# A two-layer graph-attention block on eight cores: W times a on TensorE, masked scores written back into PSUM, and new orders on every engine

## The chip, the cores and the metric

One Trainium2 chip, all 8 NeuronCores. Each core runs the same program on its own eighth of the batch and no data goes between cores. The metric is device time in microseconds of the slowest core; less is better. PE is TensorE (PEld its weight loads), DVE is VectorE, ACT is ScalarE, POOL is GpSimd, SP is SyncE, which only issues DMAs here.

## The reference, cut to what matters

x is (64, 128, 256): a core has 8 units of 128 tokens by 256 channels. adj is a 128x128 mask, shared by all units.

```
h  = relu(layernorm(x))
hw = h @ W                                   # W 256x256
s1, s2 = hw @ a[:256], hw @ a[256:]          # the kernel: h @ (W @ a1), h @ (W @ a2)
e  = leaky_relu(s1[:, None] + s2[None, :], 0.2) * adj
x  = x + elu(softmax(e) @ hw + beta * hw)
h  = relu(layernorm(x))
q, k, v = h @ w_qkv                          # 8 heads of 32
p  = softmax(where(adj == 0, -inf, q @ k.T / sqrt(32)))
o  = (p @ v) @ w_proj + b_proj
x  = x + o + layernorm(o) * gamma + beta_ln
```

## The kernel before, in words

Everything stays in SBUF from one load of x to one store per unit. A unit is 128 tokens on the partitions, two units are a group. The order of work is written out by hand, one list of calls for each engine (PE from L467, ACT from L747, DVE from L1026, POOL from L1278, and the stores of SP from L295), and the `turns(...)` tables at L27 to L97 turn each list into semaphore values. Engines take their lists strictly in order, so a call that waits holds everything behind it.

First layer, for each unit u. DVE: `layer_stats(0, u)`, `layer_moments`, `centred(u)` (x less its mean, L903). PE: `z_turn(0, u)` (two 128x128 transposes, L332). ACT: `h_copy` (relu out of the bank, L678). PE: `gat_product(u)` (L338): hw with two more columns, D and D+1, for s1 and s2. These columns of the weights `wx` are W times a. Before the change they are made on DVE by `w_times_a(i)` (L852): PE spreads one half of a over all partitions with a one-row matmul (`spread_a`, L320), and DVE multiplies and sums W's rows with it, four instructions of 128x256 in all. Units 0 and 1 have their columns of W first (`gat_product_without_sums`) and the two s-columns later (`gat_sums`), which wait for `wa_ready`. Then `hw_copy` (ACT), `s2_turn` (PE, L357), `leaky` (ACT, L695), `e0_masked` (DVE, L923), `p0_exp` and `p0_scale` (ACT, L701 and L707), `p0_turn` (PE), `p0_t_copy` (DVE, adds beta on the diagonal), `att0` (PE, L365), `h_exp` (ACT), `elu_low` and `elu_high` (DVE), giving x1. `spread_beta` (PE, L324) waits for the load of beta and stands ahead of the first product.

Second layer, for each unit or group: statistics on DVE, `norm` on POOL or DVE, `z_turn(1, u)`, `h_high` (ACT) and `h_low` (DVE): h in two parts. `q_product`, `k_product`, `v_product` of a group are 12 matmuls each (L312), copied out by ACT or DVE. `wq_high` (ACT) and `wq_low` (POOL or DVE, L1223) split the weights in two parts.

The part around the scores: `scores(u)` (PE, L415) are 16 matmuls into the banks 0 to 3, which are `score[0]` and `score[1]`, two banks each and half of the heads each. `maxima(u, s)` (DVE, L976) takes one half: four fused instructions of 128x128 that add the mask, write the sum to `masked[u % 2]` in SBUF and give the row's minimum (the scores are negated). `p_exp(u, s)` (ACT, L733) reads `masked` and writes `p`, four instructions with the row sum, each followed by a read of the accumulator. The next `scores` may overwrite the banks when both `maxima` of the unit before are done; `masked` is there twice, so that `maxima(u)` waits for `p_exp(u - 2)`. Then `p_turn` (PE, L423), `p_t_copy` (ACT L741 or DVE), `av` (PE, L440), `inverse`, `inv_spread`, `inv_turn`, `inv_copy`, `normalise` (L1004), `proj` (PE, L459), `layer_stats(2, u)`, `centre`, `residual` (DVE), `add_eps`, `inverse_std` (L1248), `scale_y` (L1271) and `add_residual` (POOL), and the store. Unit 7 has its last step, `result(7)` (L1023), on DVE.

`keep_warm(bank, n)` puts n matmuls of 128x512 bf16 without use on PE (L465), so that it doesn't stand still. There are 15 of them, all in the first 20 us.

Units don't come in their number's order. Before, the second layer's scores go 1, 0, 2, 3, 4, 5, 6, 7, and the last of PE's list is `inv_turn(7)`, `av(6)`, `av(7)`, `proj(6)`, `proj(7)`.

## Time and profile before

| what | us |
|---|---|
| median of 3 runs (86.74 to 87.34) | 86.78 |
| the profiled execution's own time | 86.88 |
| its span on the slowest core, first to last instruction | 85.1 |
| spans of cores 0 to 7 | 82.2, 83.4, 83.0, 84.6, 83.2, 85.1, 82.3, 84.0 |
| busy on that core: PE, DVE, ACT, POOL | 76.2, 64.8, 59.5, 39.4 |

The span is what the trace shows; 1.78 us of the execution's time lie around it. A row of the chain gives start, length and what ran; a row of the timeline gives start, length, engine, line and operation. Where instructions of one engine overlap at their ends, their price is the distance from one start to the next, which is shorter than the length of one.

### The profile page before, as it was taken

The page shows a single profiled execution, that of the slowest core. Times are in us where ns is not written, and L with a number is a line of the kernel's source. Part 1 is how long each engine was busy: PE and PEld are TensorE (multiplying, and loading weights), DVE is VectorE, ACT ScalarE, POOL GpSimd, SP SyncE. Part 2 cuts the span into 40 slices and gives each one's busy share as a digit, 9 for nine tenths or more (in the row PEclk, how much of TensorE's full clock was granted, in tenths as well). Part 3 has the DMA queues.
Part 4 walks back from the last instruction along what each step waited for, and adds up shares of the span by engine and source line. Part 5 has one row for each costly group of instructions (what it writes and reads, how often), then busy time and mean ns, then how long its engine had stood idle before and what let it go on. Part 6 is the DMA issues. An engine that isn't in the chain of part 4 may idle for free.

```text
span 85.1 us, 2093 instructions; the slowest of 8 cores (82.2 to 85.1 us)
## 1 busy us (share of the span) xinstructions
PE 76.2 (90%) x645; PEld 59.7 (70%) x645; DVE 64.8 (76%) x306; ACT 59.5 (70%) x223; POOL 39.4 (46%) x85
## 2 busy tenths in 40 slices
PE   4995999899999799999999999999999999999300
PEld 1442777668665688899979887878997876978100
DVE  3421960698999899799999897999569999746960
ACT  0321021998999999589899999899997888980000
POOL 5230340044364848994202950091730279747850
PEclk9999999999999999999999999999999999999995
DMA  1799714850000000000000000001010000310103
GB/s 31 164 250 260 250 62 141 73 33 4 0 0 4 0 8 0 0 0 0 8 0 0 8 0 0 8 0 65 0 58 11 0 0 4 126 66 0 62 0 123
DMA packets 3523, 3.87 MB, mean 46 GB/s; under 512 B 309, under 2 KB 3255, under 8 KB 3512
## 3 DMA queue, kind: packets, MB, share of 16 engines
q1 hardware_dynamic: 2548, 2.36, 11.9%
q10 hardware_dynamic: 964, 1.38, 5.3%
q8 instruction: 5, 0.08, 0.4%
q14 instruction: 6, 0.05, 0.2%
HBM read 2.69 MB, written 1.05 MB: 44 GB/s over the span
## 4 chain that ended last, share of the span: by engine, by line
PE 78%; DMA 7%; ACT 4%; POOL 2%; DVE 2%; ACTq 2%; issue 1%; POOLq 0%
PE bank L312 21%; PE bank L338 9%; PE bank L423 9%; PE bank L459 7%; DMA beta_row<-in_L_gnn_beta_dram 7%; PE score L415 6%; PE bank L440 5%; PE bank L332 4%; PE bank L365 3%; PE bank L465 3%; PE bank L451 3%; PE bank L357 1%; PE bank L456 1%; POOL rstd L1248 1%; ACT wq_hi L668 1%
## 5 line engine op out<-in xcount | busy, mean ns | idle before, releaser
L733 ACT ACTIVATE p<-masked,neg_max 128x128 f32<-128x128 f32 x64 | 24.9, 396 | 1.0 <-DVE neg_max L976 1.0
L1235 POOL TENSOR_TENSOR var_eps<-moments,eps 128x1 f32<-128x1 f32 (+1 forms) x18 | 3.8, 212 | 29.9 <-DVE moments L897 29.8
L976 DVE CUSTOM_DVE_ANT_0 masked<-score,mask_add 128x128 f32<-128x128 f32 x64 | 14.4, 284 | 0.3 <-PE score L415 0.3
L733 ACT ACTIVATION_READ_ACCUMULATOR p<-masked,neg_max 128x1 f32 x64 | 12.4, 194 | 0.0
L1248 POOL TENSOR_TENSOR rstd<-var_eps,minus_half 128x1 f32<-128x1 f32 (+1 forms) x18 | 10.9, 604 | 1.3
L338 PE MATMUL bank<-wx,h 128*128 128x258 f32 (+2 forms) x40 | 11.2, 416 | 0.2 <-ACT h L678 0.2
L338 PEld LDWEIGHTS bank<-wx,h 128*128 128x128 f32 x40 | 8.3, 233 | 1.9 <-ACT h L678 0.6
L312 PE MATMUL bank<-h_hi,wq_lo 128*128 128x256 f32 x32 | 9.4, 293 | 0.0
L312 PE MATMUL bank<-h_lo,wq_hi 128*128 128x256 f32 x32 | 9.0, 281 | 0.0
L423 PE MATMUL bank<-ident,p 128*128 128x128 f32 x64 | 9.0, 276 | 0.0
L312 PE MATMUL bank<-h_hi,wq_hi 128*128 128x256 f32 x32 | 9.0, 281 | 0.0
L741 ACT ACTIVATE p_t<-bank 128x512 f32<-128x512 f32 x13 | 7.4, 595 | 2.1 <-PE bank L423 2.1
L465 PE MATMUL bank<-warm 128*128 128x512 bf16 x15 | 7.2, 546 | 1.4 <-DVE warm L1026 1.2
L459 PE MATMUL bank<-wp,inv_t 128*128 128x256 f32 x32 | 8.2, 379 | 0.0
L423 PEld LDWEIGHTS bank<-ident,p 128*128 128x128 f32 x64 | 7.2, 141 | 1.0 <-DVE inv_t L996 0.2
L678 ACT ACTIVATE h<-bank 128x256 f32<-128x256 f32 x7 | 2.7, 382 | 7.0 <-PE bank L332 7.0
L312 PEld LDWEIGHTS bank<-h_hi,wq_lo 128*128 128x128 f32 x32 | 6.0, 188 | 0.5 <-issue 0.3
L312 PEld LDWEIGHTS bank<-h_lo,wq_hi 128*128 128x128 f32 x32 | 6.0, 188 | 0.0
L312 PEld LDWEIGHTS bank<-h_hi,wq_hi 128*128 128x128 f32 x32 | 6.0, 188 | 0.0
L332 PE MATMUL bank<-ident,z 128*128 128x128 f32 x30 | 6.0, 294 | 0.0
L415 PE MATMUL score<-k,q 32*128 32x128 f32 x128 | 5.8, 295 | 0.0
L459 PEld LDWEIGHTS bank<-wp,inv_t 128*128 128x128 f32 x32 | 5.5, 190 | 0.5
(104 smaller groups left out, 191.4 us busy)
## 6 DMA issues: line engine op xcount, KB each, us to landing
out_dram<-exp_h SPq DMA_DIRECT2D x8, 128.0 KB, 1.8
wq<-in_L_gnn_w_qkv_dram ACTq DMA_DIRECT2D x1, 768.0 KB, 9.1
xs<-in_x_dram SPq DMA_DIRECT2D x2, 256.0 KB, 6.4
xs<-in_x_dram SPq DMA_DIRECT2D x2, 128.0 KB, 3.3
wx<-in_L_gnn_W_dram ACTq DMA_DIRECT2D x1, 256.0 KB, 4.6
xs<-in_x_dram ACTq DMA_DIRECT2D x1, 256.0 KB, 7.6
wp<-in_L_gnn_w_proj_dram SPq DMA_DIRECT2D x1, 256.0 KB, 2.9
lnb<-in_L_gnn_ln_beta_dram SPq DMA_DIRECT2D x1, 128.0 KB, 4.3
```

Source lines behind the costliest of these rows:

```text
L312: mm = pe.matmul(dst, lhs(i, c), rhs(j, c), start=(n == 0), stop=(n == 3 * C - 1))
L332: mm = pe.transpose(bk[Z_BANK[k][u]][:, c * N:(c + 1) * N], z[u][:, c * P:(c + 1) * P], ident[:, :])
L338: mm = pe.matmul(bk[HW_BANK[u]][:, first:last], h[g][:, c, b * N:(b + 1) * N], wx[:, c, first:last], start=(c == 0), stop=(c == C - 1))
L415: mm = pe.matmul(bk[j][:, c * N:(c + 1) * N], q[g][rows, c, tok], k[g][rows, c, tok], start=True, stop=True)
L423: mm = pe.transpose(dst[:, i, :], p[u % NP][:, s * HC + i, :], ident[:, :])
L440: mm = pe.matmul(bk[AV_BANK[u]][j * HD:(j + 1) * HD, c * N:(c + 1) * N], v[g][:, b, hh * HD:(hh + 1) * HD], p_t[u % NP][:, j * C + c, :], ...
L459: mm = pe.matmul(dst, o_t[u][:, c * N:(c + 1) * N], wp[:, c, :], start=False, stop=(c == C - 1))
L465: pe.matmul(bk[bank][:, :], warm[:, 0:P], warm[:, :], start=True, stop=True)
L733: ins = act.activation(p[u % NP][:, at, :], masked[u % 2][:, at, :], ACT.Exp, scale=-1.0, bias=neg_max[u][:, s, j, c:c + 1], accum_out=sum ...
L741: act.activation(p_t[u % NP][:, s * HC:(s + 1) * HC, :], heads(bk[PT_BANK[u, s]])[:, :, :], ACT.Copy).then_inc(p_t_act, 1)
L976: ins = dve.tensor_tensor_reduce(masked[u % 2][:, s * HC + j * C + c, :], src[:, j, c, :], mask_add[:, :], 1.0, HIGHEST, ALU.add, ALU.min, ...
L1248: pool.tensor_tensor(rstd[k][g][:, cols], var_eps[k][g][:, cols], minus_half[:, cols], ALU.pow).then_inc(rstd_ready[k], 1)
```

## The change

- W times a goes to TensorE. a is loaded as two rows (`a_sb`), and turned (`a_turn`, two small transposes; copied out by DVE, `a_copy`). W is turned by four 128x128 transposes (`w_turn`) and copied out by ACT (`w_t_copy`, 128x512). `w_times_a` is then four matmuls of 128x128 by two columns, and DVE copies the result (128x4) into `wx` (`wa_copy`). `spread_a` and DVE's `w_times_a` go. `spread_beta` moves behind the products of units 0 and 1; both `gat_sums` stand behind it.
- `maxima` writes the sum back into the score bank that it reads, `p_exp` reads the bank, and both `masked` buffers go, with the wait for `p_exp(u - 2)`. `scores` of the next unit now wait for `p_ready` of both halves of the unit before.
- `centred(0)` and `centred(4)` are done on POOL.
- All five lists, the bank tables and the shares of ACT and DVE in the copies are new. The scores go 0, 1, 2, 4, 3, 6, 5, 7. `keep_warm` has 14 matmuls. PE's list ends with `proj(6)`, `p_turn(7, 0)`, `proj(5)`, `p_turn(7, 1)`, `inv_turn(7)`, `av(7)`, `proj(7)`. DVE copies five halves of p_t instead of three, q of groups 1 and 2, k of group 3, v of group 2.

```diff
+            def a_turn():
+                pe.wait_ge(a_loaded, 16)
+                pe.wait_ge(pool_const, 1)
+                for c in range(C):
+                    mm = pe.transpose(bk[WA_BANK][:, 2 * c:2 * c + 2], a_sb[:, c * P:(c + 1) * P], ident[0:2, 0:2])
+                mm.then_inc(a_turned, 1)
+            def w_turn():
+                pe.wait_ge(w_loaded, 16)
+                pe.wait_ge(pool_const, 1)
+                for m in range(C):
+                    for c in range(C):
+                        mm = pe.transpose(bk[WT_BANK][:, m * D + c * P:m * D + (c + 1) * P], wx[:, c, m * P:(m + 1) * P], ident[:, :])
+                mm.then_inc(w_turned, 1)
+            def w_times_a():
+                pe.wait_ge(a_t_ready, 1)
+                pe.wait_ge(w_t_ready, 1)
+                for c in range(C):
+                    for m in range(C):
+                        mm = pe.matmul(bk[WA_BANK][:, 4 + 2 * c:6 + 2 * c], w_t[:, m, c * P:(c + 1) * P], a_t[:, m, :],
+                                       start=(m == 0), stop=(m == C - 1))
+                mm.then_inc(wa_done, 1)
-                pe.matmul(bk[A_BANK[i]][:, 0:D], ones_row[:, :], a_row[:, i * D:(i + 1) * D], start=True, stop=True).then_inc(a_spread, 1)
...
             keep_warm(7, 5)
-            spread_a(1)
-            spread_a(0)
+            a_turn()
             pe.wait_ge(pool_const, 1)
+            keep_warm(6, 3)
+            z_turn(0, 0)
             keep_warm(5, 1)
-            z_turn(0, 0)
-            keep_warm(4, 1)
+            w_turn()
+            pe.wait_ge(h_ready, HS[0])
+            keep_warm(6, 2)
+            z_turn(0, 1)
+            gat_product_without_sums(0)
+            w_times_a()
+            gat_product_without_sums(1)
+            pe.wait_ge(wa_ready, 1)
             spread_beta()
...
+            gat_sums(0)
+            gat_sums(1)
             pe.wait_ge(beta_ready, 1)
...
# ACT
+            def w_t_copy():
+                act.wait_ge(w_turned, 1)
+                act.activation(flat(w_t), bk[WT_BANK][:, :], ACT.Copy).then_inc(w_t_ready, 1)
...
-                        ins = act.activation(p[u % NP][:, at, :], masked[u % 2][:, at, :], ACT.Exp, scale=-1.0,
+                        ins = act.activation(p[u % NP][:, at, :], src[:, j, c, :], ACT.Exp, scale=-1.0,
...
# DVE
+            def a_copy():
+                dve.wait_ge(a_turned, 1)
+                dve.tensor_copy(a_t[:, :, :], bk[WA_BANK][:, 0:2 * C].rearrange("p (c i) -> p c i", i=2)).then_inc(a_t_ready, 1)
+            def wa_copy():
+                dve.wait_ge(wa_done, 1)
+                dve.tensor_copy(wx[:, :, D:DS], bk[WA_BANK][:, 2 * C:4 * C].rearrange("p (c i) -> p c i", i=2)).then_inc(wa_ready, 1)
...
                 dve.wait_ge(scores_done, SCORES[u])
-                if u >= 2:
-                    dve.wait_ge(p_ready, P_EXPS[u - 2, s])
...
-                        ins = dve.tensor_tensor_reduce(masked[u % 2][:, s * HC + j * C + c, :], src[:, j, c, :], mask_add[:, :], 1.0,
+                        ins = dve.tensor_tensor_reduce(src[:, j, c, :], src[:, j, c, :], mask_add[:, :], 1.0,
                                                        HIGHEST, ALU.add, ALU.min, neg_max[u][:, s, j, c:c + 1])
...
# POOL
+            def centred(u):
+                pool.wait_ge(moments_ready[0], MOMENTS[0][u])
+                pool.tensor_scalar(z[u][:, :], xs[g][:, b, :], moments[0][g][:, b, 0:1], 1.0, ALU.subtract, ALU.mult).then_inc(z_pool[0], 1)
```

PE's new list from the first scores on (the waits that hold a call are in brackets):

```
scores(0); v(0); q(1); z_turn(1,4); z_turn(1,5); k(1)
[p_ready (0,0)] scores(1); inv_turn(0); q(2); att0(7); p_turn(0,1); k(2)
[p_ready (1,0)] scores(2); p_turn(1,1); inv_turn(1); p_turn(0,0); p_turn(1,0); v(1); av(0); v(2); z_turn(1,6)
[p_ready (2,1)] scores(4); p_turn(2,1); inv_turn(2); proj(0); av(1); z_turn(1,7); p_turn(2,0); proj(1)
[p_ready (4,1)] scores(3); p_turn(4,1); q(3); k(3); inv_turn(4); av(2); p_turn(3,0)
[p_ready (3,1)] scores(6); p_turn(3,1); inv_turn(3); proj(2); av(3); p_turn(4,0); p_turn(6,1); proj(3)
[p_ready (6,0)] scores(5); inv_turn(6); av(4); p_turn(6,0); v(3); p_turn(5,0); proj(4)
[p_ready (5,1)] scores(7); p_turn(5,1); inv_turn(5); av(6); av(5); proj(6); p_turn(7,0); proj(5); p_turn(7,1); inv_turn(7); av(7); proj(7)
```

ACT's new list between the exponentials, from the first of them:

```
p_exp(0,1); v(0); p_exp(0,0); h_high(4); h_high(5); k(1); p_exp(1,1); p_exp(1,0); h_exp(7); p_t(0,1); k(2); p_t(1,1); inv(1)
p_exp(2,0); p_exp(2,1); v(1); h_high(6); p_t(2,1); p_exp(4,0); p_exp(4,1); h_high(7); p_t(4,1); p_exp(3,0); q(3); p_exp(3,1); p_t(3,1)
p_exp(6,1); p_exp(6,0); p_t(4,0); p_t(6,1); inv(6); p_exp(5,0); p_exp(5,1); v(3); p_t(5,0); p_t(5,1); inv(5); p_exp(7,0); p_exp(7,1)
p_t(7,0); p_t(7,1); inv(7)
```

## Rows read from the trace of the kernel before

**Rows 1.** Five stretches of core 5: length, busy time (instructions) of each engine.
```profile
8.00:14.50 6.50, 6.50 (x20) 4.82 (x21) 3.56 (x15) 0.86 (x2) 1.64 (x4) 1.00 0.51 164
14.50:34.70 20.20, 19.16 (x111) 14.21 (x109) 17.54 (x76) 18.42 (x60) 10.22 (x21) 1.00 0.16 14
34.70:69.20 34.50, 34.44 (x399) 30.07 (x398) 30.91 (x166) 31.93 (x136) 14.96 (x26) 1.00 0.03 10
69.20:79.40 10.20, 10.20 (x116) 8.11 (x112) 7.62 (x36) 6.66 (x25) 7.51 (x15) 1.00 0.12 41
```

**Rows 2.** Chain that ended last, its first 15 us: start, us, what.
```profile
2.19 5.61 DMA beta_row<-in_L_gnn_beta_dram
...
9.40 1.71 PE bank L338 x4
11.11 0.43 PE bank L465
...
14.51 0.21 PE bank L465
```

**Rows 3.** DMA issues of the page: KB, us from issue to landing.
```profile
wx<-in_L_gnn_W_dram ACTq DMA_DIRECT2D x1, 256.0 KB, 4.6
```

**Rows 4.** PE's s2_turn, L357, on core 0 and then on core 5: first and last start.
```profile
L357 PE MATMUL bank<-ident,hw x8: 271/312/323, 11.7 to 26.2; 128*128 128x128 f32 x8
...
L357 PE MATMUL bank<-ident,hw x8: 271/313/323, 14.6 to 29.1; 128*128 128x128 f32 x8
```

**Rows 5.** Chain, from the first scores to the last: start, us, what.
```profile
34.75 0.66 PE score L415 x16
...
41.23 0.44 PE bank L423 x4
...
44.48 3.04 PE bank L312 x24
...
50.95 0.57 PE bank L440 x16
...
53.08 0.86 PE bank L459 x4
...
69.23 0.66 PE score L415 x16
```

**Rows 6.** Timeline of ACT, a p_t copy and the exponentials behind it.
```profile
49.59 0.58 ACT L741 ACTIVATE p_t<-bank 128x512 f32<-128x512 f32 x1
50.06 0.40 ACT L733 ACTIVATE p<-masked,neg_max 128x128 f32<-128x128 f32 x1
...
50.45 0.40 ACT L733 ACTIVATE p<-masked,neg_max 128x128 f32<-128x128 f32 x1
```

**Rows 7.** Timeline of DVE, neighbouring instructions of maxima.
```profile
36.87 0.28 DVE L976 CUSTOM_DVE_ANT_0 masked<-score,mask_add 128x128 f32<-128x128 f32 x1
...
37.08 0.28 DVE L976 CUSTOM_DVE_ANT_0 masked<-score,mask_add 128x128 f32<-128x128 f32 x1
```

**Rows 8.** Groups by line: mean ns after the busy us.
```profile
L701 ACT ACTIVATE p<-e,neg_max 128x128 f32<-128x128 f32 x8 | 3.2, 399 | 0.2
...
L695 ACT ACTIVATE e<-bank,hw 128x128 f32<-128x128 f32 x8 | 2.8, 367 | 1.8 <-PE bank L357 1.8
...
L923 DVE CUSTOM_DVE_ANT_0 e<-e,adj_sb 128x128 f32<-128x128 f32 x8 | 2.2, 288 | 3.6 <-ACT e L695 3.5
```

**Rows 9.** POOL's norm, L1254: min/median/max ns.
```profile
L1254 POOL TENSOR_SCALAR z<-x,neg_mean,rstd x5: 553/581/977, 25.7 to 49.7; 128x256 f32<-128x256 f32 x5
```

**Rows 10.** Timeline of ACT, the last exponential of unit 7.
```profile
73.77 0.39 ACT L733 ACTIVATE p<-masked,neg_max 128x128 f32<-128x128 f32 x1
```

**Rows 11.** Chain, its end: start, us, what.
```profile
80.10 0.61 POOL exp_h L1271
...
80.94 0.56 POOL rstd L1248
...
81.52 0.94 DVE exp_h L1023
```

More of the change, by code:

```diff
@@ L614, in _ @@
[L614 to L619 removed]
+            pe.wait_ge(o_t_ready, NORMALISED[1])
+            proj(1)
+            pe.wait_ge(p_ready, P_EXPS[4, 1])
+            scores(3)
+            pe.wait_ge(y_ready, CENTRES[0])
+            p_turn(4, 1)
+            wait_h1(3)
+            q_product(3)
+            pe.wait_ge(p_t_act, P_T_ACT[4, 1])
```

836 lines of the change are left out of this document (409 added, 427 removed).

## The prediction

> **What bounds the kernel now.** I read the busy times by stretch first. From 34.7 to 69.2 us PE is busy 34.44 of 34.50 us and from 69.2 to 79.4 all of 10.20 [rows 1]: behind the first scores PE sets the pace. ACT with 31.93 and DVE with 30.91 of 34.50 us are close behind [rows 1], so there is little room for a wait between engines. From 14.5 to 34.7 us ACT has 18.42 of 20.20 us, and PE's work there is partly filler.
>
> Then the chain of waits, its first part: the chain runs through the load of beta from 2.19 to 7.80 us, and then through PE [rows 2]. Matmuls run at half speed until 14.51: a filler matmul costs 0.43 us at 11.11 and 0.21 us at 14.51, the levels of 1.2 and 2.4 GHz; the product of one unit costs 1.71 us there [rows 2], double of the fast price. The granted clock of the page says 1.00 all along [rows 1], so I go by distances between matmuls.
>
> Then the cores. Core 0 has a span of 82.2 us and core 5 one of 85.1. The first s2_turn stands at 11.7 us on core 0 and at 14.6 us on core 5 [rows 4]: 2.9 us, just the difference of the spans. What is won ahead of the first s2_turn comes out at the end, one for one.
>
> The end of the chain: PE stops at 79.4 us and 5.7 us follow. In them POOL has scale_y of unit 6 in hand (80.10, 0.61 us) ahead of the last rstd (80.94), and the last step on DVE takes 0.94 us beside POOL's last add [rows 11].
>
> **The change, part by part.** I cut the span in four: A up to the first scores (34.75 us), B from there to the last scores (69.23, so 34.5 us), C from the last scores to the end of PE's work (10.2 us), D behind it (5.7 us) [rows 1, 5].
>
> *A, the start.* PE no longer waits for beta, since spread_beta stands behind two products. What PE does instead on a core whose clock is low: five fillers, a_turn and three fillers to about 5.3 us; centred(0) on POOL (0.58 us [rows 9], behind add_eps, so z at some 5.1 us) is in time for z_turn(0,0); two transposes 0.43, a filler 0.43, and w_turn with four transposes of 0.21, 0.86, to 7.05. W, issued in the first 2 us, lands 4.6 us after its issue [rows 3], ahead of w_turn, so it holds nobody. Two fillers 0.86, z_turn(0,1) 0.43 and the product of unit 0 1.71: 10.0 us. w_t_copy on ACT (0.58 [rows 6]) lies beside the fillers, and it stands ahead of h_copy(1), which has nothing to read before 8.3. Then w_times_a (eight passes bound by their weight loads, 0.21 slow, 0.11 fast, as a 128-column transposition), product 1, spread_beta, both gat_sums, a filler, z_turn of units 3 and 2, and the first s2_turn. All slow this is 1.7 + 1.7 + 0.5 + 1.6 + 0.4 + 0.9 = 6.8, so 16.8 us; all fast 3.3, so 13.3. DVE's four 128x256 instructions for W times a go, but DVE was waiting there: worth nothing by itself.
>
> The clock decides. On core 5 PE stood still ahead of the beta load and became fast near 14.5; core 0, whose beta came earlier, was past the same point 2.9 us sooner [rows 2, 4]. In the new list PE has work from the start with hardly a hole, so I expect the fast level on the slowest core near 10.5 us: the first s2_turn at 13.7, 0.9 us earlier than on core 5. Unit 1's columns, and the turns of 3 and 2, come with it, which before came after. ACT, which is full from there to the first scores [rows 1], starts as much earlier, and h_exp(7) is moved behind the first exponentials. I take A = -1.0. Ends: -2.2 (fast from 8 us on) and +1.3 (slow throughout, 16.8, of which the reordered calls take back a part).
>
> wq_low(2) stands ahead of wq_low(0) on POOL, 1.3 us each, and q_product(0) waits for the second; by ACT's list wq_high(0) comes some 5 us ahead of that product, so it is hidden; if not it costs up to 1 us, which is in A's upper end.
>
> *B, the scores.* What goes is the wait of maxima for masked. What comes is a closed loop: scores(u) may start only when both halves of the last exponentials are done, and the exponentials only after scores and one half of maxima. Everything behind `scores` on PE waits with it. The loop: scores 0.66 [rows 5], four maxima at 0.21 from start to start, 0.84 [rows 7], three hand-overs of about 0.1, eight exponentials at 0.39 [rows 6], 3.12: 4.92 us. ACT reading PSUM has no row for Exp; the nearest are L695, which reads PSUM at 367 ns, and L701, which reads SBUF at 399 with the same shape [rows 8]. I take 0.03 off each: 0.36, 2.88 for eight, and a loop of 4.68. Its ends are 0.35 and 0.39 for the exponential. The maxima reading PSUM cost 0.28, those of the first layer from SBUF to SBUF 0.288 [rows 8]: no difference. Writing PSUM from DVE has no row; I take 0, with ends -0.02 and +0.06.
>
> Against the loop stands PE's own work of each turn, by the new list, at product 1.52 (3.04 for 24), p_turn 0.44, av 0.57, proj 0.86 and 0.12 for the bias, scores 0.66 [rows 5], half a p_turn for inv_turn and z_turn, 0.43 for att0:
>
> - scores 0 to 1: 0.66 + 3 products 4.56 + 2 z_turn 0.44 = 5.66; loop with v_copy (0.47) between the halves 5.15.
> - 1 to 2: 0.66 + 0.22 + 3.04 + 0.43 + 0.44 = 4.79; loop 4.68.
> - 2 to 4: 0.66 + 3 p_turn 1.32 + 2 small ones 0.44 + 3.04 + 0.57 = 6.03; loop, with 2.1 us of other ACT work in a gap of 1.8, 4.98.
> - 4 to 3: 0.66 + 0.88 + 0.44 + 1.96 + 0.57 = 4.51; loop 4.68.
> - 3 to 6: 0.66 + 0.88 + 3.04 + 0.22 + 0.57 = 5.37; loop with q_copy 5.15.
> - 6 to 5: 0.66 + 1.32 + 0.22 + 1.96 + 0.57 = 4.73; loop 4.68.
> - 5 to 7: 0.66 + 0.22 + 0.57 + 0.88 + 1.52 + 0.98 = 4.83; loop 4.68.
>
> The larger of each pair gives 5.66 + 4.79 + 6.03 + 4.68 + 5.37 + 4.73 + 4.83 = 36.1. In four turns the two are within 0.2 us, and PE, in order, can't make up what it waited: 0.1 each, 36.5. B = 36.5 - 34.5 = +2.0. This isn't pure loss: the old stretch left more of PE's work for behind the last scores. Ends: +0.8 (PE alone, products at 1.43 back to back) and +4.3 (exponential 0.39, maxima 0.06 dearer, hand-overs 0.15 more: turns of 5.8, 5.3, 6.0, 5.3, 5.8, 5.3, 5.3).
>
> The copies moved to DVE (two halves of p_t more, three of q, k, v for three of before) lie on an engine with 3.6 us left of 34.5 [rows 1]; none stands ahead of a maxima that the loop waits for, except p_t_copy(3,0), which fits into the scores' 0.66.
>
> A rule of the Trainium skill bears on both halves of this. In "VectorE: DVE Perf Modes", section "The TRN2 errata", the fixed part of a ScalarE instruction is 224 cycles with an SBUF source and 172 with PSUM, at 1.2 GHz 43 ns less (an estimate from the page), and that of VectorE is 58 and 120 cycles, 65 ns more with PSUM. For ACT the trace goes the same way with 32 ns; by the page the loop would be 4.58 and B at most 0.1 less. For DVE the trace has 284 ns from PSUM and 288 from SBUF, so the page's surcharge isn't seen for this instruction. Were it paid on the write, maxima would be 0.26 us dearer a turn; this is the first rival below.
>
> *C, behind the last scores.* Before, PE had two units and v_product(3) left. Now its path there isn't work but latency: scores 0.73 with its last result, maxima 0.84 and hand-overs, ACT's v, p_t(5,0), p_t(5,1), inv_copy(5) until 2.1; p_exp(7,0) and (7,1) to 5.0; p_turn(7,1) to 5.6; p_t_copy 0.6 to 6.3; av to 7.0; normalise to 7.5; proj to 8.4. PE's work in it is 7.1. Before, the last exponential ended at 74.2 [rows 10], 5.2 us ahead of PE's end; now 3.4. C = 8.4 - 10.2 = -1.8, ends -2.2 and -1.0.
>
> *D, the tail.* POOL is through with unit 5 before unit 7's moments, so add_eps doesn't wait (0.4 us won), and the last DVE step has no POOL instruction beside it: 0.45 for 0.94 [rows 11]. D = -0.9, ends -1.2 and 0.
>
> Sum: -1.0 + 2.0 - 1.8 - 0.9 = -1.7 us. The profiled execution took 86.88 us with 1.78 around its span; 83.4 + 1.78 = 85.2 us. Against the median of 86.78, 0.1 lower, that is -1.8%.
>
> **The rivals.**
>
> 1. *The loop over the score banks decides* (slower). Place: the wait for p_ready ahead of scores. For it: PE's work and the loop are within 0.2 us in four of seven turns, and PE can't pass the wait. Against: the rows show no dearer PSUM access on DVE. With B = +4.3 and the exponentials of unit 7 dearer too (C = -1.5): -1.0 + 4.3 - 1.5 - 0.9 = +0.9, 87.8 us. It turns the sign once a turn costs 5.4 us on average instead of 4.93 before (34.5 / 7).
> 2. *The start gets later.* w_turn, w_t_copy, w_times_a and wa_copy are now a chain over three engines, and both sums, spread_beta, a filler and two z_turns stand ahead of the first s2_turn. If the clock stays low to 14.5, A = +1.3: 87.5 us. For it: core 5 did stay low so long. Against: its PE had stood still before.
> 3. *Exponentials from PSUM cost what they did* (the change doesn't do what it says for ACT). Loop 4.92; turns 5.66, 4.92, 6.03, 4.92, 5.62, 4.92, 4.92 and 0.4: 37.4, B = +2.9, 86.1 us.
> 4. *More is won.* Fast PE from 8 us on, A = -2.2, and turns bound by PE alone with few waits, B = +1.3: -3.6, 83.3 us.
>
> **How the numbers follow.** Forecast 0.42, rival 4 0.20, rival 1 0.14, rival 2 0.12, rival 3 0.12. The measurement tells about 1% from no change, 85.9 to 87.7 us. Faster than that: 0.36 of the forecast, all of rival 4, 0.04 of rival 3, 0.60. Within: 0.06 of the forecast, 0.07 of rival 3, 0.07 of rivals 1 and 2 together, 0.20. Slower: 0.20, nearly all from rivals 1 and 2. The ends of all terms added give 82.1 and 91.3, which needs four misses in one direction; the range that leaves out 2 in 10 is 83.0 to 87.7. The forecast's own range is 84.3 to 86.1.
>
> **What would show it.** A: the first s2_turn on the slowest core near 13.7 us, the first scores near 33.7, and the cores' spans closer together than 2.9 us. If the filler matmuls are still 0.43 apart at 13 us, A is wrong. B: L733's successor at about 0.36 from start to start (0.39 is rival 3), maxima still 0.21 (0.27 is rival 1), the last scores 36.5 us after the first, with small idle times of PE whose releaser is ACT's exponential. C: 8.4 us from the last scores to PE's end. D: 4.8 us behind it, the last DVE step near 0.45 us. If PE's idle time behind the first scores is over 4 us the forecast is wrong even where the total agrees.

## The result, and the profile after

The kernel after takes 91.88 us (median of 4, 91.63 to 93.82), the kernel before beside it 86.77 us: a ratio of 1.0615, 95% interval 1.0544 to 1.0685. The forecast was 85.2 us within 83.0 to 87.7. It is slower, by 5.1 us, and outside the range. Some executions of any kernel here are a per cent or more longer than its others, in one die or in all: ratios leave them out, medians don't, and of e7 and e8 below only one execution of four is free of it, with 89.22 and 90.88 us.

Names are written as in the kernel; lines are those of the kernel whose view is shown. In all fences of this section it is the kernel after, core 1, the slowest (span 89.8, 91.63 us for the execution), unless another is named.

The busy times by stretch: length, then PE, PEld, DVE, ACT, POOL with instructions, granted clock, DMA share, GB/s.

```profile
14.40:37.00 22.60, 19.77 (x98) 15.19 (x97) 17.27 (x72) 17.56 (x59) 11.60 (x23) 0.87 0.12 14
37.00:76.20 39.20, 38.18 (x416) 32.13 (x415) 36.16 (x174) 30.08 (x136) 16.41 (x29) 1.00 0.04 12
76.20:85.30 9.10, 8.19 (x96) 5.74 (x95) 7.29 (x34) 5.88 (x23) 5.84 (x12) 1.00 0.09 32
```

By the four parts of the prediction, core 5 of before [rows 1, 5] against this core: the first scores come at 37.0 (34.7), A = +2.3; the stretch of the scores is 39.15 us (34.5), B = +4.7; PE ends 9.1 us behind the last scores (10.2), C = -1.1; 4.5 us follow (5.7), D = -1.25. The sum is +4.7, just the difference of the spans.

In the first of these stretches the granted clock is 0.87 where before had 1.00. The page's row of the clock in 40 slices of the span (2.24 us each), on core 1:

```profile
PEclk9999995799999858999999999999999999999997
```

And the same row on core 0:

```profile
PEclk9999999999999999999999999999999999999995
```

On core 1 the clock fell back twice, from 13.6 to 17.0 and from 30.7 to 34.1 us (granted clock 0.52 and 0.53 there). Five of the eight cores show the early fall and seven the late one; before has neither on any core. In the late fall the matmuls of q's product stand 0.21 us apart, and 0.12 behind it, the levels of 1.2 and 2.4 GHz. From the first s2_turn to the first scores it takes 20.6 us on core 0, which has no fall, 21.4 with the late one and 22.4 to 22.5 with both; before took 20.1 on every core. So A = +2.3 on core 1 is nothing from the first s2_turn (14.6 us in both), 0.5 from the new order, and 1.8 from the two falls. Ahead of the first s2_turn, the chain of waits shows PE at the fast level by 10.57 us (w_times_a, L337, eight passes of 0.10) and slow again behind 13.6 (four transposes in 0.85):

```profile
9.09 1.49 PE bank L358 x4
10.57 0.79 PE bank L337 x8
...
13.95 0.85 PE bank L352 x4
```

In the stretch of the scores, one bare turn (no other work in the loop), from the scores of unit 6 to those of unit 5. PE by the timeline (start us, us):

```profile
65.98 0.73 PE L435 MATMUL score<-k,q 32*128 32x128 f32 x16
...
69.01 1.11 PE L443 MATMUL bank<-ident,p 128*128 128x128 f32 x8
69.87 0.36 PE L476 MATMUL bank<-bias_parts,pick 128*128 128x256 f32 x1
70.07 1.02 PE L479 MATMUL bank<-wp,inv_t 128*128 128x256 f32 x4
71.03 0.39 PE L435 MATMUL score<-k,q 32*128 32x128 f32 x4
```

VectorE by the timeline, the first of the maxima:

```profile
66.77 0.30 DVE L1003 CUSTOM_DVE_ANT_0 score<-score,mask_add 128x128 f32<-128x128 f32 x1
66.98 0.14 DVE L1003 DVE_READ_ACCUMULATOR2_ANT neg_max<- 128x1 f32 x1
66.98 0.33 DVE L1003 CUSTOM_DVE_ANT_0 score<-score,mask_add 128x128 f32<-128x128 f32 x1
67.23 0.14 DVE L1003 DVE_READ_ACCUMULATOR2_ANT neg_max<- 128x1 f32 x1
67.23 0.33 DVE L1003 CUSTOM_DVE_ANT_0 score<-score,mask_add 128x128 f32<-128x128 f32 x1
```

ScalarE by the timeline, the first exponentials and the last:

```profile
67.91 0.37 ACT L764 ACTIVATE p<-score,neg_max 128x128 f32<-128x128 f32 x1
68.17 0.19 ACT L764 ACTIVATION_READ_ACCUMULATOR p<-score,neg_max 128x1 f32 x1
68.26 0.36 ACT L764 ACTIVATE p<-score,neg_max 128x128 f32<-128x128 f32 x1
...
70.32 0.40 ACT L764 ACTIVATE p<-score,neg_max 128x128 f32<-128x128 f32 x1
```

Read it as a circle first: scores at 65.98, first maxima 0.79 later, first exponential 1.14 behind those, the last of eight ends 2.81 behind that (70.72), and the next scores at 71.03: 5.05 us. A maxima now follows the last after 0.25 us (0.21 in [rows 7]) and an exponential after 0.345 (0.39 in [rows 6]).

But PE has no idle time in this turn either. From the first matmul of proj(3) to the scores it takes 0.96 us, and just as long in e6 below, whose scores wait for no exponential (core 2, the same place):

```profile
65.52 1.03 PE L460 MATMUL bank<-wp,inv_t 128*128 128x256 f32 x4
66.48 0.50 PE L416 MATMUL score<-k,q 32*128 32x128 f32 x8
```

So the loop and PE's own list end together here. In the chain of waits the turn lies on PE alone, and its transposes are dearer than in [rows 5]: p_turn, L443, takes 0.59 us behind the scores and 1.04 for two of them.

```profile
66.71 0.59 PE bank L443 x4
...
69.08 1.04 PE bank L443 x8
```

Of the whole stretch the view of waits names one idle time of PE, in the first turn, ahead of z_turn(1, 5):

```profile
PE bank L352 <- DVE x L982: 0.9, 1, 0.9
```

The same reading over all seven turns of this core, worked out from the three timelines (all in us behind the turn's scores):

```
turn (from, to)   5th of the maxima   last exponential ends   next scores   predicted turn
0 to 1            2.20                5.34                    6.97          5.66
1 to 2            1.76                4.75                    4.98          4.79
2 to 4            2.99                5.52                    6.20          6.03
4 to 3            2.15                4.80                    5.09          4.68
3 to 6            2.98                5.50                    5.73          5.37
6 to 5            2.09                4.74                    5.05          4.73
5 to 7            1.76                4.74                    5.13          4.83
```

In five of the seven the next scores start 0.23 to 0.39 us behind the last exponential. That alone doesn't show that they waited for it. By the distances of PE's matmuls the wait ahead of scores holds PE in two turns, 0.14 us in 1 to 2 and 0.07 in 3 to 6. In 4 to 3 proj(1) waits 0.2 us for normalise(1), and in 2 to 4, 6 to 5 and 5 to 7 PE is through its list when the scores start, or within 0.05 us of it. With every distance between two of PE's matmuls taken as it is where nothing is waited for, PE's list is some 37.4 us for the seven turns; the loop alone, 0.24 us behind each last exponential, is 37.0 (both estimates from these timelines). In turns 2 to 4 and 3 to 6 the second half of the maxima is late by 1.0 us, since VectorE has layer_stats, p_t_copy(0, 0) and layer_moments, or layer_moments, centre, residual and inverse, between the halves. In the first turn PE waits for x1 of unit 6. VectorE by the timeline there:

```profile
40.16 1.51 DVE L976 SCALAR_TENSOR_TENSOR x<-exp_h,xs 128x256 f32<-128x256 f32 x1
```

GpSimd by the timeline, beside it:

```profile
38.86 2.53 POOL L1296 TENSOR_TENSOR xs<-x,lnb_m 128x512 f32<-128x512 f32 x2
```

elu_low(6) takes 1.51 us beside two x1_beta of GpSimd and ends 0.28 us behind them; 0.42 us is what it takes where they aren't (in the run e13 below).

The end of the chain, which answers to [rows 11]:

```profile
86.27 0.19 POOL var_eps L1266
...
86.50 0.59 POOLq L128
...
87.12 0.48 DVE exp_h L1050
```

GpSimd has nothing else in hand, and the last step takes 0.48 us.

### The profile page after: what moved, and what is told of

It reads as the page before. It is cut to its first block, busy times and chain, and to the rows that moved or that the text cites. A ratio compares the mean times of both kernels' runs of the same rounds, so it can differ in the third digit from the quotient of the medians.

```text
span 89.8 us, 2092 instructions; the slowest of 8 cores (86.5 to 89.8 us)
## 1 busy us (share of the span) xinstructions
PE 78.7 (88%) x654; PEld 61.2 (68%) x654; DVE 67.6 (75%) x304; ACT 57.1 (64%) x221; POOL 39.9 (45%) x84
## 3 DMA queue, kind: packets, MB, share of 16 engines
HBM read 2.69 MB, written 1.05 MB: 42 GB/s over the span
## 4 chain that ended last, share of the span: by engine, by line
PE 67%; ACT 12%; DVE 10%; DMA 3%; issue 2%; POOL 2%; POOLq 1%; DVEq 0%
PE bank L311 17%; PE bank L443 8%; PE bank L479 7%; PE bank L358 7%; PE score L435 6%; PE bank L460 5%; PE bank L352 4%; DMA xs<-in_x_dram 3%; PE bank L485 3%; PE bank L471 3%; ACT p L731 2%; ACT hw L721 2%; PE bank L385 2%; ACT p L737 2%; DVE score L1003 2%
## 5 line engine op out<-in xcount | busy, mean ns | idle before, releaser
L764 ACT ACTIVATE p<-score,neg_max 128x128 f32<-128x128 f32 x64 | 22.6, 375 | 3.6 <-DVE neg_max L1003 3.6
L1003 DVE CUSTOM_DVE_ANT_0 score<-score,mask_add 128x128 f32<-128x128 f32 x64 | 16.5, 322 | 1.0 <-PE score L435 1.0
L764 ACT ACTIVATION_READ_ACCUMULATOR p<-score,neg_max 128x1 f32 x64 | 13.7, 214 | 0.0
L311 PE MATMUL bank<-h_hi,wq_lo 128*128 128x256 f32 x32 | 10.2, 319 | 0.0
L443 PE MATMUL bank<-ident,p 128*128 128x128 f32 x64 | 9.8, 281 | 0.0
L772 ACT ACTIVATE p_t<-bank 128x512 f32<-128x512 f32 x11 | 6.6, 614 | 4.9 <-PE bank L443 4.9
L1003 DVE DVE_READ_ACCUMULATOR2_ANT neg_max<- 128x1 f32 x64 | 9.1, 142 | 0.0
L352 PE MATMUL bank<-ident,z 128*128 128x128 f32 x30 | 6.6, 320 | 2.5 <-DVE x L982 0.9
L443 PEld LDWEIGHTS bank<-ident,p 128*128 128x128 f32 x64 | 6.9, 140 | 1.9 <-issue 0.6
L352 PEld LDWEIGHTS bank<-ident,z 128*128 128x128 f32 x30 | 4.1, 162 | 5.4 <-POOL z L1284 1.6
L721 ACT ACTIVATE hw<-bank,rstd 128x258 f32<-128x258 f32 x8 | 3.8, 481 | 5.1 <-PE bank L358 5.1
```

Source lines behind the costliest of these rows:

```text
L311: mm = pe.matmul(dst, lhs(i, c), rhs(j, c), start=(n == 0), stop=(n == 3 * C - 1))
L352: mm = pe.transpose(bk[Z_BANK[k][u]][:, c * N:(c + 1) * N], z[u][:, c * P:(c + 1) * P], ident[:, :])
L443: mm = pe.transpose(dst[:, i, :], p[u % NP][:, s * HC + i, :], ident[:, :])
L721: act.activation(hw[u][:, :], bk[HW_BANK[u]][:, 0:DS], ACT.Copy, scale=rstd[0][g][:, b:b + 1]).then_inc(hw_ready, 1)
L764: ins = act.activation(p[u % NP][:, at, :], src[:, j, c, :], ACT.Exp, scale=-1.0, bias=neg_max[u][:, s, j, c:c + 1], accum_out=sums[u][:, ...
L772: act.activation(p_t[u % NP][:, s * HC:(s + 1) * HC, :], heads(bk[PT_BANK[u, s]])[:, :, :], ACT.Copy).then_inc(p_t_act, 1)
```

## The experiments

All times are medians; "first scores to end" is the span less what lies ahead of the first scores, the same on all cores to 0.3 us unless a range stands: 50.4 us in before, 52.3 to 52.8 in after. "Turn" is the distance of two scores.

### e1 and e2: the masked scores back in SBUF, with the new orders

e1 is after with a `masked` tile again and scores that wait for the maxima alone; e2 has the same tile, and the scores still wait for the exponentials.

```diff
-  ins = dve.tensor_tensor_reduce(src[:, j, c, :], src[:, j, c, :], ...
+  ins = dve.tensor_tensor_reduce(masked[m % 2][:, s * HC + j * C + c, :], src[:, j, c, :], ...
   # e1 alone, ahead of each scores(...):
-  pe.wait_ge(p_ready, P_EXPS[...])
+  pe.wait_ge(max_ready, MAXIMA[...])
```

Expected of e1: 

> The changed kernel with all its new orders, but maxima writes masked to SBUF again (two buffers) and scores wait only for the maxima of the unit before. Theory L (the loop scores, maxima, exponentials, scores sets the turns of the changed kernel): the stretch from the first to the last scores falls from 39.1 us to 36 to 37, as maxima go back from 0.25 to 0.21 us from start to start and PE no longer waits for the exponentials; the exponentials go from 0.345 to 0.39. The whole is some 2 to 3 us shorter than the changed kernel: about 89.5 us. Theory O (the new orders cost it, whatever the loop): the stretch stays at 38.5 or more, the whole at 91.5 or above. The first turn, 6.97 us, stays near 7 by either, since elu_low(6) on DVE takes 1.5 us there beside POOL's additions.

Expected of e2: 

> As the kernel before this one, but scores wait for both halves of the exponentials as in the changed kernel: the loop is closed, only the place of masked is undone. Theory L: a turn is 0.17 us shorter by the maxima of one half and 0.34 longer by eight exponentials from SBUF, so turns of 5.3 for 5.1 us and the whole about 1 us above the changed kernel, 93 us. Rival M (the dearer write into PSUM is what slows it, not the closed loop): the whole falls to 90 us or below.

Measured: e1 91.65 us (ratio to before 1.0507, 1.0411 to 1.0604), e2 91.73 (1.052, 1.0422 to 1.0617). The stretch of the scores is 38.3 to 38.9 and 38.5 to 39.1 us. e2 came between its two branches. Neither the place of the masked scores nor the wait is worth more than these intervals can tell (after: 1.0544 to 1.0685) in this order of work. That isn't "no loop": e9 shows what the same wait costs in another order.

### e3 and e9: the loop closed in the old orders

Both are before, with each scores waiting for both halves of the exponentials of the unit last in the banks, and h_high(6) one exponential later. e3 also writes the masked scores in place, e9 keeps them in SBUF.

```diff
   def scores(u):
+      if u in before:
+          pe.wait_ge(p_ready, max(P_EXPS[before[u], 0], P_EXPS[before[u], 1]))
```

Expected of e3: 

> The kernel before, with nothing changed but the masked scores written back into their banks, exponentials from the banks, scores behind both halves of the exponentials of the unit before (and h_high(6) one place later on ACT, so that this can run). Theory L: each turn costs at least the loop of 5.1 us, and the old order has three turns below it (3.9, 4.0, 3.1 us) and puts ACT's copies between the exponentials: the stretch from the first to the last scores grows from 34.5 to 38 us or more, the whole to 90 to 92 us. Theory O: under 1 us more than before, 87.5 us.

Expected of e9: 

> The kernel before, whose scores wait for both halves of the exponentials of the unit that was last in the score banks (they waited for its maxima); masked scores stay in SBUF and the high part of h of unit 6 comes one exponential later. It is the earlier experiment (100.33 us, stretch of the scores 46.2 to 47.8) without the in-place part. If the wait for the exponentials alone makes that cost in the old orders: stretch of the scores 45 to 47 us and 98.5 to 100.5 us in all. If writing into PSUM makes a good part of it: 39 to 43 and 92 to 96.

Measured: e3 100.33 us (1.1486, 1.1373 to 1.1598), e9 100.65 (1.1646, 1.1566 to 1.1727), with 46.2 to 47.8 and 46.2 to 48.4 us for the stretch of the scores. e3 was expected at 90 to 92. Closing the loop costs 12 to 14 us in the old orders, and writing in place on top of it nothing that shows. In these runs the clock falls back within that stretch too, so part of the price is a PE that stands waiting and is then slow. The new orders are what makes a closed loop bearable; they aren't a gain of their own.

### e4 and e5: where W times a is made

e4 is before with a_turn, w_turn, w_times_a on PE and their copies; e5 is after with W times a on VectorE as in before.

```diff
 # e5
-            a_turn()
+            spread_a(0)
+            spread_a(1)
...
-            w_turn()
...
-            w_times_a()
```

Expected of e4: 

> The kernel before, with nothing changed but W times a made by PE from the turned W, with spread_beta where it was. Theory L says nothing of it. If the chain w_turn, w_t_copy, w_times_a, wa_copy is what makes the start later: the first s2_turn moves by +1 us or more and the whole to 88 us. If it is covered by the load of beta and the products: within 0.4 us of before, 86.8; the granted clock stays at its level once it has risen in both cases.

Expected of e5: 

> The kernel after with only the product W times a put back on VectorE (one spread of a per half by TensorE, two groups of VectorE products); masked scores stay in their banks and all new orders stay. If W times a on TensorE is what made the start later: the first turn of s2 at 11.7 to 12.7 us on every core, first scores at 33 to 35 us (37.1 on core 1 of after), no return of the slow clock at 15 to 20 us, the stretch of the scores (39.2) and the rest behind them (13.6) unchanged, 88 to 89 us in all. If the new orders of the start alone are to blame: first scores as in after (36 to 37) and 91 to 92 us.

Measured: e4 92.5 us (1.061, 1.0517 to 1.0702), e5 89.7 (1.0346, 1.0242 to 1.0449). Both are worse than expected. In e4 the stretch of the scores is unchanged (34.5); the first s2_turn stands at 13.6 to 16.6 us (11.7 to 14.6 in before), and on two cores the fast level came only at 22 to 23 us, which set the time. The timeline of PE on its core 0:

```profile
11.46 1.71 PE L339 MATMUL bank<-a_t,w_t 128*128 128x2 f32 x8
13.43 2.93 PE L360 MATMUL bank<-wx,h 128*128 128x2 f32 x8 [0.26 <-DVE wx L887]
...
19.41 0.61 PE L487 MATMUL bank<-warm 128*128 128x512 bf16 x1 [0.26 <-ACT h L705]
```

A filler still takes its slow price at 19.4 us. In e5 the first s2_turn stands at 12.7 to 13.9 us on all cores (12.2 to 14.6 in after), and the early fall of the clock is gone: over all runs with the new orders it appears in 19 of 64 core profiles with W times a on PE and in none of 40 without. It comes without an idle time of PE ahead of it (6.40 of 6.40 us busy from 8.0 to 14.4 on core 1 of after). What of PE's work provokes it (the thin two-column passes are the candidate) wasn't tried alone.

### e6: the new orders alone

Both named parts undone (the edits of e1 and e5 together).

Expected: 

> The kernel after with both named parts undone: W times a on VectorE, and the masked scores in a tile of their own with scores that wait for the maxima alone. What is left of the change is the new orders and banks. If the new orders cost by themselves: stretch of the scores 38.3 to 38.9 us as in the kernel with the masked scores in SBUF, the rest 14.1, first scores at 33 to 35: 86.5 to 88 us in all. If each of the two parts carries its cost and the orders are neutral: 86 to 87 us with a stretch of the scores near 34.5 and a rest near 15.9.

Measured: 90.44 us (1.0466, 1.0362 to 1.0569); stretch of the scores 38.3 to 38.9, first scores to end 52.4 to 53.0. The total is above both branches. The orders by themselves carry 3.6 of the 5.1 us: 2.0 to 2.6 of it lie behind the first scores, the rest ahead of them, where the late fall of the clock stands on seven of eight cores (21.2 to 22.6 us from the first s2_turn to the first scores, 20.6 on the core without it).

The rest isn't as easily shared out. Against e6, writing in place with the closed loop (e5) is 0.7 us less, and W times a on PE (after against e5) 2.2 us more: 3.6 - 0.7 + 2.2 = 5.1 (4.0 - 1.0 + 2.3 = 5.3 by the ratios). The other road goes by e1: W times a on PE first is 0.4 us by the ratios, and writing in place with the loop 0.9 more, 4.0 + 0.4 + 0.9 = 5.3. Of these four steps behind e6 only the 2.2 is clear of the intervals. The traces agree with it: the early fall stands on five cores of after and on none of e1.

What keeps e6's turns long is in its trace. PE is busy for 37.76 of 38.91 us on core 2, and these are its idle times:

```profile
PE bank L333 <- DVE x L957: 0.6, 1, 0.6
PE bank L424 <- ACT p_t L748: 0.3, 1, 0.3
```

Its turns are 6.52, 4.75, 6.53, 4.86, 5.70, 5.10 and 5.44 us. The first has the first of the two idle times, and the next five are PE's own list with at most 0.4 us of waiting in one of them. In the last turn p_turn(5, 0) starts 0.24 us behind the first half of the exponentials of the same unit, and p_turn(5, 0) and proj(4) stand ahead of scores(7) in PE's queue. There the queue closes the loop though no wait of the scores does.

### e7 and e10: fillers where PE waits ahead of the first scores

```diff
+            keep_warm(0, 2)
             gat_product(3)
...
+            keep_warm(0, 1)
             z_turn(1, 1)
             p0_turn(5)
             p0_turn(4)
+            keep_warm(0, 3)
             z_turn(1, 0)
+            keep_warm(1, 5)
             p0_turn(7)
```

e7 is after with these eleven, e10 is e5 with them.

Expected of e7: 

> The kernel after with eleven more matmuls of the warm tile (nine of them in the three idle places between 26 and 30 us, two ahead of the product of unit 3). If the clock fell at 31 to 36 us because TensorE idled for 0.7 and 1.4 us ahead of it: that fall is gone, and from the first turn of s2 to the first scores it takes 20.6 to 21.4 us on every core instead of up to 22.5; total 90 to 91 us. If idling has nothing to do with it, the fall stays, and the fillers cost up to 1 us: 91.5 to 92.5.

Expected of e10: 

> The kernel after with W times a back on VectorE and the eleven warm fillers: both causes of the late first scores removed, in-place scores and the new orders kept. If start and score stretch are two separate costs: no fall of the clock, first scores 20.6 to 21.1 us behind the first turn of s2 (20.1 in before), stretch of the scores 38.3 to 38.9 and rest 13.6 as in after, and 88 to 89 us in all, which leaves 1.5 to 2 us over before for the orders of the score stretch alone. If the fillers only helped by chance of the day: falls of the clock on several cores and 89.5 to 90.5.

Measured: e7 91.0 us (89.22 to 91.38), e10 89.42 (1.032, 1.0244 to 1.0396). The late fall of the clock is gone on all 32 cores of the four profiles with the fillers (it was on 7 of 8 in after, 5 of 8 in e5, 7 of 8 in e6), so it needs PE's idle 0.7 and 1.4 us ahead of z_turn(1, 0) and p0_turn(7). These don't suffice: core 0 of after has the same two idle times, and its clock stays. The first scores stand 21.1 us behind the first s2_turn in e10 on every core, 20.6 on the cores without a fall and without fillers, and 20.1 in before: 0.5 us is the new order's own and 0.4 to 0.5 the price of the fillers. In the totals the fillers are worth 0.2 us from e5 to e10, which is within the intervals, and the one comparable execution of e7 is too little to tell their worth in after.

### e8 and e13: the first turn, and VectorE relieved

e8 is after with x1_beta(1), x1_beta(2) and x1_beta(3) behind inverse_std(1, 6, 7) on GpSimd. e13 is e10 with that, and with norm(7), norm(6) and inv_spread of units 0, 2, 6 and 5 moved from VectorE to GpSimd (two waits on PE keep the banks in order).

Expected of e8: 

> The kernel after with the two 128x512 additions of GpSimd (x1 and beta, groups 1 and 2) moved behind the inverse deviations of units 6 and 7. If the first turn is long (6.97 us) since these additions slow VectorE's low part of the elu of unit 6 (1.51 us) and TensorE waits for it: the first turn falls to 5.7 to 6.0 us and the stretch of the scores from 39.2 to 38.0 to 38.3, with 90.5 to 91 us in all. If another wait stands right behind it: the next turns grow by the same and the total stays at 91.5 to 92.

Expected of e13: 

> The kernel with W times a on VectorE and the fillers (89.42 us; stretch of the scores 38.7 to 39.0, rest 13.6), with two norms and four spreads of the inverse sums moved from VectorE to GpSimd (by their pitch of 0.33 and 0.25 us some 1.7 us less for VectorE) and two of GpSimd's 128x512 additions moved behind the first exponentials. If VectorE's sum of work bounds the stretch: it falls by 1.5 to 2.5 us to 36.5 to 37.3 and the total to 87 to 88. If a chain of waits over several engines sets it: it stays at 38 to 39 and the total at 89 to 90.

Measured: e8 92.77 us (90.88 to 96.75), which says little on its total; its first turn falls to 5.87 us as expected, but the third grows from 6.2 to 7.4 to 7.6 and the fourth from 5.1 to 5.9, because the additions now lie beside the norms and a spread that VectorE makes (1.14, 1.03 and 1.13 us each there, 0.41, 0.41 and 0.29 without). e13: 89.15 us (1.0275, 1.0206 to 1.0343). Its first turn is 5.87 us too, the last one 5.58 for 5.13, all others are as in e10, though VectorE has 1.3 us less to do. VectorE's sum of work is not the bound.

### e11 and e12: a third of the products

The two passes with low parts are left out of q, k and v, in before (e11) and after (e12).

```diff
-                    for i, j in ((1, 0), (0, 1), (0, 0)):
+                    for i, j in ((0, 0),):
```

Expected of e11: 

> The kernel before with a third of its products for q, k and v: only the pass of high parts by high parts is left, the two passes with low parts are left out (108 matmuls of 0.117 us pitch in the stretch of the scores become 36). If TensorE is what bounds the stretch of the scores in before: it falls from 34.5 us to what ScalarE has to do there (31.9 us busy), 31.5 to 33. If it is bound by something else: it stays at 34 to 34.5.

Expected of e12: 

> The kernel after with the same edit (the two passes with low parts left out). If its stretch of the scores is bound by TensorE's work: it falls by up to 9 us from 38.7 to 39.2, down to what VectorE has to do (36.2 us busy) or to seven loops of 4.7 to 5 us (33 to 35). If the loop over the score banks, or VectorE in it, already is the bound: it falls by under 2 us, to 37 or more.

The busy times of the stretch of the scores, core 0 of e11:

```profile
32.40:66.80 34.40, 28.48 (x327) 22.98 (x326) 29.84 (x166) 31.94 (x136) 15.40 (x27) 0.95 0.03 10
```

The same view, core 4 of e12:

```profile
33.30:72.00 38.70, 32.00 (x336) 24.72 (x335) 35.31 (x174) 29.82 (x134) 16.33 (x28) 0.93 0.04 12
```

PE has 6 us less to do, and the stretch stays at 34.4 to 35.1 us in before and at 38.7 to 41.7 in after. The clock now falls within it on seven cores of e11 and on all of e12; on the one core of e11 where it doesn't, the stretch is 33.9. The totals, one execution each, are 85.1 and 92.31 us. On core 4 the last four turns of e12 are 5.23, 5.74, 5.05 and 5.13 us, those of after 5.09, 5.73, 5.05 and 5.13. The second of the four has 2 us less of products, and still takes as long: there the exponentials and the wait ahead of scores set it. In the last one PE now stands still ahead of p_turn(5, 0):

```profile
70.43 0.63 PE L443 MATMUL bank<-ident,p 128*128 128x128 f32 x4 [0.85 <-ACT p L764]
```

So after has two bounds of nearly the same length, PE's list and the loop: e6 takes the wait of the loop away and keeps PE's list, e12 shortens PE's list and keeps the loop, and neither is much shorter. Both at once wasn't tried. PE was 34.44 of 34.50 us busy in before [rows 1] and yet was not alone in setting its pace.

### e14, e15, e16 and e18: a known load

One copy of 128x256 more per unit: on VectorE behind the second half of the maxima (e14 in after, e15 in before), on ScalarE behind the second half of the exponentials (e16 in after, e18 in before).

```diff
                 ins.then_inc(max_ready, 1)
+                if s == second[u]:
+                    dve.tensor_copy(load[:, :], wx[:, 0, 0:D])
```

Expected of e14: 

> The kernel after with one more VectorE instruction per unit, a copy of 128x256 in SBUF behind its second half of the maxima (0.2 to 0.35 us each, seven in the stretch of the scores, 1.4 to 2.5 us). If VectorE bounds that stretch: it grows by the whole of what they take. If it has slack there: by under 0.5 us.

Expected of e15: 

> The same load in the kernel before. Its VectorE is busy for 30.9 of 34.5 us and its ScalarE for 31.9. If VectorE alone bounds before as well: plus 1.4 to 2.5 us in the stretch of the scores. If ScalarE or TensorE does in before and VectorE became the bound only by the change: under 0.7 us.

Expected of e16: 

> The kernel after with one more ScalarE instruction per unit, a copy of 128x256 in SBUF behind its second half of the exponentials (0.3 to 0.4 us each, 2.1 to 2.8 us in the stretch of the scores). If VectorE bounds the stretch and ScalarE has its 9 us of slack: under 0.8 us more. If ScalarE, in the chain from exponentials to the next scores, sets it: 2 us or more.

Expected of e18: 

> The kernel before with one more ScalarE instruction per unit, a copy of 128x256 behind its second half of the exponentials (0.45 us each in the run of after, 0.33 to 0.4 from start to start, seven in the stretch of the scores). If ScalarE's queue (31.9 us busy of 34.5) is what bounded before: plus 2.2 to 3 us in the stretch of the scores. If it is VectorE's alone: under 1 us.

Measured in the stretch of the scores: e14 39.0 to 40.8 us (38.7 to 39.2 in after), with most of it in the first turn and 0.2 us in each of turns 4, 6 and 7 (two cores have no fall of the clock, and there it is 2 us more than core 0 of after); e15 36.1 (34.5), in the first, fourth, sixth and last turns; e16 39.0 to 39.5, all but the third turn (6.5) unchanged; e18 35.6. The seven copies in the stretch take 2.6 us on VectorE of e15 by the distance to what follows (0.2 each, but 0.5 and 1.05 for two), and 2.2 to 2.4 on ScalarE of e18. In after ScalarE takes them for 0.3 us of the stretch, VectorE for up to 2; in before 1.6 us of VectorE's load and 1.1 of ScalarE's are paid. The totals, one execution each, are 92.41, 88.73, 92.04 and 87.45 us.

### e17: the queues opened

e1's open kernel with e10's start, scores(3), scores(5) and scores(7) moved ahead of the transposes in PE's queue, and the maxima of units 5 and 7 ahead of the inverses of 6 and 5.

```diff
+            pe.wait_ge(max_ready, MAXIMA[6, 0])
+            scores(5)
             p_turn(4, 0)
             p_turn(6, 1)
...
-            pe.wait_ge(max_ready, MAXIMA[6, 0])
-            scores(5)
```

Expected: 

> Masked scores in SBUF, scores that wait for the maxima alone, W times a on VectorE and the fillers (the kernel with the orders alone: first scores to the end 52.4 to 53.0 us), with the scores of units 3, 5 and 7 moved ahead of the transposes and the projection that stand before them in TensorE's queue, and the maxima of units 5 and 7 ahead of the inverses of units 6 and 5 in VectorE's. If the new orders close the loop in the queues even where no wait does: ScalarE's exponentials follow each other more closely, first scores to the end falls to 50.5 to 51.8 us, the total to 86.5 to 88. If something else sets the turns: 52.2 to 53 us and 88.5 to 89.5.

Measured: 90.71 us (1.0439, 1.0375 to 1.0503), first scores to end 54.1 us, worse than both branches. The scores of 3, 5 and 7 now come 3.1, 3.0 and 4.7 us behind the last, but those of 6, which need q and k of the last group, 8.2, and the exponentials of unit 7 end later (45.4 us behind the first scores, 44.3 in e6). The hand-made opening undid a balance elsewhere, so it doesn't settle what a better opening of the queues would be worth.

## Why the prediction was wrong

Two steps failed, and A missed by more than B: A by 3.3 us (forecast -1.0, measured +2.3), B by 2.7 (+2.0 and +4.7). Both lie outside the ends that the prediction gave them, and the measured total lies outside the sum of all its ends too (91.3 there; its terms add up to 91.5).

**A, the start.** The fast level came near 10.5 us, as forecast. The step that failed is that it would stay, which was put on "PE has work from the start with hardly a hole" and on no row. The first s2_turn on the slowest core was forecast at 13.7 us and stands at 14.6, where it was (0.9 us, 0.5 of it since the early fall makes a filler and four transposes slow); the new order itself takes 0.5 us more from there to the first scores; and the clock fell back once or twice on seven cores, at a price of 0.8 to 1.0 us each (1.8). The late fall needs PE's idle times (e7, e10). The early one goes with W times a on PE (e5), which costs 2.2 us in the total, more than the fall alone. "Worth nothing by itself" was right for VectorE's removed work and wrong for what PE took on. The second rival (+1.3, a clock that stays low to 14.5 us) named the part, with another mechanism. The centred(0) that GpSimd makes was priced 0.58 us from [rows 9] and took 1.14.

**The bound of before.** "PE sets the pace" took a full row for the only bound. e11 took 6 us of work off PE, and the stretch is 0.5 us shorter at most. Loads on VectorE and on ScalarE are both paid in part (e15, e18), so a chain over these two is as long as PE's list; it wasn't isolated.

**B, the turns.** The forecast took the larger of PE's list and the loop in each turn, which was the right form: 36.1 us, and 36.5 with its allowance. Both were priced too short. By the measured lengths the larger of each pair gives 37.8, and the first turn has 1.3 us of waiting on top:

- PE's list was put at 35.9 us and is some 37.4. A group of transposes was priced at 0.44 us for four [rows 5], where it stood behind others of its kind. Behind the scores or av, p_turn takes 0.59, and z_turn and inv_turn take 0.37 for 0.22.
- The bare loop was put at 4.68 us and is 5.0. The exponential from PSUM was right (2.88 for eight, measured 2.81). The maxima were not: "Writing PSUM from DVE has no row; I take 0" and "the rows show no dearer PSUM access" against 0.25 for 0.21 us, within the stated end of +0.06, plus a longer accumulator read (142 ns for 83), so that the first exponential starts 1.14 us behind the first maxima, for 0.84 and a hand-over. The last hand-over, from the exponential to the scores, is 0.24 us for 0.1 where nothing else holds the scores.
- "None stands ahead of a maxima that the loop waits for": in turns 2 to 4 and 3 to 6 VectorE has 1.0 us of other work between the halves, and the last exponential ends 0.75 us later than in a bare turn. The prediction looked at ScalarE's queue for such work (v_copy, q_copy) and not at VectorE's.
- The first turn was PE's own 5.66 us. It took 6.5 to 7.0, since elu_low(6) stood beside two GpSimd additions. e8 and e13 bring it to 5.87 by moving them; it is 5.9 to 6.0 as well on the five cores of e5 whose clock fell ahead of it, where the additions, in their old place, are all but through when elu_low(6) starts. The Trainium skill has the rule: "SBUF — State Buffer", section "SBUF: two separate sides", says that VectorE with two SBUF inputs and GpSimd with an instruction that reads SBUF lock one pair of ports against each other for a whole instruction. The trace agrees, 1.51 us for 0.42, ended 0.28 us behind GpSimd's.

The first rival put the loss in the wait for p_ready ahead of the scores. Its B of +4.3 is near the +4.7, but in part by luck: it had the exponential at 0.39 us (0.345 measured) and turns of 5.3 for 5.05, and had no wait in the first turn. The wait that it named holds PE for some 0.2 us in all, and without it (e1, e6) the stretch is as long. Its total, 87.8, kept A = -1.0. Nor did the sign that the prediction gave come: PE's idle time behind the first scores is 1.9 us, not over 4.

**Was it the in-place write?** Not by what these runs can tell. e6 has neither the write nor the wait and nearly the same stretch. Behind the first scores e5, which closes the loop and reads PSUM, takes 51.7 to 52.5 us and e6 52.4 to 53.0; in the totals the 0.7 us between them are within the intervals. So the two named parts of the loop (dearer maxima, cheaper exponentials, the wait) about cancel within the new order, and the loss behind the first scores is in going over to it: 50.4 us in the old order and 52.4 to 53.0 in the new one. What fills the turns of the new order is PE's list; whether an order exists that has both short wasn't tried.

**C and D.** -1.1 and -1.25 for -1.8 and -0.9: the sum was right (-2.35 for -2.7), the last step 0.48 us for 0.45.

For these instructions 45 ns less were measured for ScalarE with PSUM as its source, and 40 ns more for VectorE once it wrote to PSUM as well. By the cycles in the Trainium skill, "VectorE: DVE Perf Modes", section "The TRN2 errata", it would be 43 ns less and 65 ns more with a PSUM source (estimates from the page). For ScalarE the trace agrees; for VectorE reading PSUM showed no surcharge (284 ns for 288), and the 40 ns came with the write.

## What to carry over

A row at 99% busy doesn't say that an engine alone bounds a stretch: take work off it, or load its neighbours, before cutting an order around it. Where a change closes a loop over a buffer, price the loop from its first wait to its last hand-over in every turn, with what each queue, VectorE's between two halves too, has in between; where two bounds lie within 10% of each other, taking one away leaves the other, so both have to be measured. Price a group of matmuls by what stands ahead of it. An order of work made for a new dependence has a price of its own, so ask what the old order would cost with it and the new order without it.

## What was not expected of the hardware

- TensorE's granted clock went back to half after it had been full: from 30.7 us on core 1, behind idle times of 0.7 and 1.4 us, and so on seven of eight cores (the eighth had the same idle times), never with those filled by warm matmuls (0 of 32 cores).
- It also fell with no idle time ahead of it, from 13.6 us on core 1, in 19 of 64 core profiles with W times a on PE and in 0 of 40 without.
- Fewer matmuls made it fall oftener: with two passes left out the clock fell within the stretch of the scores on 7 cores of before and on all 8 of after.
- A VectorE reduction that writes PSUM follows the last after 0.25 us for 0.21 with SBUF as its target, with an accumulator read of 142 ns for 83. ScalarE's exponential with its accumulator read goes the other way, 0.345 for 0.39.
- GpSimd's subtraction of a mean, 128x256, took 1.14 and 1.30 us at the start, twice the 0.58 of its norm later on [rows 9].
